# Attention maxima as two rows of the stacked operands; attention copied by ScalarE, inverted by VectorE, scaled and added by GpSimd

**Profiler page.** How to read it: one execution, slowest core, us unless ns; L and a number is a source line. 1 busy time by engine, 2 the same in 40 slices (tenths; PEclk the granted TensorE clock), 3 DMA queues, 4 the chain that set the end, 5 groups by cost and what they waited for, 6 DMA issues and landing times.

```text
span 294.2 us, 6337 instructions
## 1 busy us (share of the span) xinstructions
PE 280.5 (95%) x2336; PEld 217.5 (74%) x2336; DVE 205.6 (70%) x394; ACT 173.2 (59%) x330; POOL 146.1 (50%) x286
## 2 busy tenths in 40 slices
PE   5989799999998999999999999999999999999996
PEld 5776678786876666666666665667998898989985
DVE  7659888469988888888898886717926724632323
ACT  2457978855333887777777786776344354434450
POOL 7894489211100028693668665086589389400000
PEclk9999699999999999999999999999999999999999
DMA  6968658998989705576660000000001000200202
GB/s 200 312 194 245 162 183 259 190 270 256 317 221 336 272 19 164 173 218 220 183 179 3 0 2 1 2 3 0 2 0 54 20 0 6 69 0 0 74 0 71
DMA packets 27310, 35.90 MB, mean 122 GB/s; under 512 B 5184, under 2 KB 16272, under 8 KB 27280
## 3 DMA queue, kind: packets, MB, share of 16 engines
q1 hardware_dynamic: 27184, 35.43, 40.6%
q10 hardware_dynamic: 96, 0.07, 0.1%
HBM read 24.42 MB, written 10.49 MB: 119 GB/s over the span
## 4 chain that ended last, share of the span: by engine, by line
PE 70%; DVE 10%; ACT 6%; issue 5%; POOL 4%; DMA 3%; ACTq 1%; SPq 1%; DVEq 0%; POOLq 0%
PE bank L1227 35%; PE bank L1355 9%; PE bank L1307 9%; PE bank L1330 5%; PE bank L1335 4%; DVE negmax L925 4%; PE bank L1373 3%; DMA halo_x<-in_x 2%; PE bank L1365 2%; PE bank L1244 2%; PE bank L1381 1%; ACTq L401 1%; ACT absd L1104 1%; ACT hid L1101 1%; POOL rstd L639 1%
## 5 line engine op out<-in xcount | busy, mean ns | idle before, releaser
L925 DVE TENSOR_REDUCE negmax<-bank 128x2 f32<-128x512 f32 x128 | 82.0, 683 | 6.9 <-PE bank L1307 6.5
L1137 ACT ACTIVATE probs<-bank 128x512 f32<-128x512 f32 x128 | 66.3, 602 | 30.5 <-PE bank L1335 30.5
L979 DVE TENSOR_TENSOR y_l<-yf,y_h 128x512 fp32r<-128x512 f32 x32 | 24.2, 755 | 38.6 <-ACT yf L1163 38.4
L1160 ACT ACTIVATE y_h<-bank,b1col 128x512 fp32r<-128x512 f32 x32 | 22.0, 689 | 47.7 <-PE bank L1227 47.6
L1227 PE MATMUL bank<-w_h,y_h 128*128 128x256 f32 x128 | 36.8, 288 | 0.4 <-DVE osb L987 0.4
L1227 PE MATMUL bank<-w_l,y_h 128*128 128x256 f32 x128 | 36.2, 283 | 0.0
L1227 PE MATMUL bank<-w_h,y_l 128*128 128x256 f32 x128 | 36.2, 283 | 0.0
L1355 PE MATMUL bank<-probs,vals 128*32 128x256 f32 x512 | 34.3, 385 | 0.0
L1307 PE MATMUL bank<-ks,qs 48*128 48x256 f32 x256 | 32.1, 328 | 1.8 <-DVE negmax L925 0.9
L1307 PEld LDWEIGHTS bank<-ks,qs 48*128 48x128 f32 x256 | 19.3, 184 | 15.9 <-DVE negmax L925 7.7
L1330 PE MATMUL bank<-negrow,pick 48*128 48x512 f32 x128 | 26.1, 403 | 0.6 <-DVE pick L1026 0.6
(11 more groups left out here) (164 smaller groups left out, 602.3 us busy)
## 6 DMA issues: line engine op xcount, KB each, us to landing
xr<-in_x SPq DMA_DIRECT2D x8, 768.0 KB, 7.5
qs<-qk_parts SPq DMA_DIRECT2D x48, 128.0 KB, 3.2
ks<-qk_parts SPq DMA_DIRECT2D x48, 128.0 KB, 3.4
qk_parts<-qk_h SPq DMA_DIRECT2D x16, 256.0 KB, 3.3
qk_parts<-qk_l SPq DMA_DIRECT2D x16, 256.0 KB, 3.7
wraw<-in_L_ffn_fc_q SPq DMA_DIRECT2D x4, 512.0 KB, 4.4
wscale<-in_L_ffn_fc_scales SPq DMA_DIRECT2D x4, 512.0 KB, 6.7
out<-osb SPq DMA_DIRECT2D x16, 128.0 KB, 1.8
```

Of the source, the lines that this page charges most:

```text
L925: eng.tensor_reduce(negmax[:, b % 2, u, v], entry_bank(key)[:, :].rearrange("p (t k) -> p t k", t=NT), AX.X, ALU.max, negate=True).then_in ...
L979: eng.tensor_tensor(y_l[:, p % 2, f], yf[:, n % 2], y_h[:, p % 2, f].bitcast(fp32), ALU.subtract).then_inc(s_y, 1)
L1137: eng.activation(probs[:, n % PBUF], p2[n % 4][:, :], ACT.Exp).then_inc(s_exp, 1)
L1160: eng.activation(y_h[:, p % 2, f], src, ACT.Silu, bias=b1col[:, f:f + 1])
```

**Old kernel.**

- time, median of 2 runs: 296.14 us (295.6 to 296.67)
- profiled execution: 295.91 us, span 294.2 us
- TensorE busy: 280.5 us (95%)
- VectorE busy: 205.6 us (70%)
- ScalarE busy: 173.2 us (59%)
- GpSimd busy: 146.1 us (50%)
- granted TensorE clock: 0.988 of full speed

**Computes.**

```python
h = edge                                        # (8, 256, 256)
x = layernorm(h)
q = einsum(x @ Wq + bq, Wp); k = einsum(x @ Wk + bk, Wp); v = x @ Wv + bv
scores = q @ k.T / sqrt(16)                     # per image and head, 256 x 256
out = softmax(scores) @ v
h = h + out
h = h + 0.5 * (silu(layernorm(h) * gamma + beta) @ w1 + b1) @ w2 + b2)   # sketch; w1, w2 dequantised
```

**Patch.** The negated maxima become two more rows of the stacks: the queries' stack gets the high and the low part of the maxima, by a store to DRAM and a load, and the keys' stack two rows of ones. So `scores_by_key` has one matmul of depth 50 where it had a `pick` matmul and one of depth 48. The exponential is taken over both heads of a unit at once. The transposed outputs of all images but the last are copied out of PSUM by ScalarE, their sums inverted by VectorE from the copy, scaled and added by GpSimd. The first scores run twelve slots ahead, not ten. The transposed maxima enter the ring at slots 1 and 5 of an image, the transposed outputs at slots 3 and 7. The dequantisation steps of GpSimd are spread over other slots, and the stacked loads are 8 transfers where they were 12.

```diff
-    AHEAD = 10
+    AHEAD = 12
-    PBUF = 11
-    OBUF = 6
+    PBUF = 12
+    PARTS = 2
+    STACK = SPLIT + PARTS
+    OBUF = 7
+    LOADS = 8
...
         def neg_after(s):
             b, i = s // UNITS, s % UNITS
-            if s == 1:
-                return (0, 1)
-            if i in (3, 7) and b + 1 < B:
+            if s >= 0 and i in (1, 5) and b + 1 < B:
                 return (b + 1, i // 4)
         def out_after(s):
             b, i = s // UNITS - 1, s % UNITS
-            if b >= 0 and i in ((3, 5) if b < B - 1 else (3, 4)):
-                return (b, i // 4 if b == B - 1 else (i - 3) // 2)
+            if b >= 0 and i in ((3, 7) if b < B - 1 else (3, 4)):
+                return (b, i // 4)
...
+            def stack_ones(r):
+                eng.wait_ge(s_ones[0], 1)
+                for v in range(2):
+                    first = HALF * v + SPLIT
+                    eng.dma_start(ks[first:first + PARTS, r]..., ones[:]...).then_inc(s_ones[1 + r], 16)
+            def store_max(b, half):
+                eng.wait_ge(s_neg, 2 * b + half + 1)
+                eng.dma_start(neg_dram[b, half], negrow[0:MROWS, half].bitcast(fp32)).then_inc(s_negst[half], 16)
+            def load_max(b, half):
+                r, c = (b // 2) % 2, (b % 2) * N
+                eng.wait_ge(s_negst[half], 16 * (b + 1))
+                for v in range(2):
+                    first = HALF * v + SPLIT
+                    src = neg_dram[b, half, HALF * v:HALF * v + 4 * PARTS].rearrange("(a u) n -> a u n", a=PARTS)
+                    eng.dma_start(qs[first:first + PARTS, r, 4 * half:4 * half + 4, c:c + N].bitcast(fp32), src).then_inc(s_maxrow[half], 16)
...
             for s in range(SLOTS):
+                if neg_after(s - 1):
+                    store_max(*neg_after(s - 1))
+                if neg_after(s - 3):
+                    load_max(*neg_after(s - 3))
...
             def add_attention(b, t):
...
+                if b < B - 1:
+                    v = out_s[:, u % 2].rearrange("p (h r) -> p h r", r=OROWS)
+                    eng.wait_ge(s_rec, u + 1)
+                    link(eng.tensor_tensor(att[:, u % 2, :]..., v[:, :, 0:D], recip[:, t]..., ALU.mult))
                 eng.tensor_tensor(h, h, att[:, u % 2, :], ALU.add).then_inc(s_h2, 1)
...
+            def invert_sums(b, t):
+                u = NT * b + t
+                wait_drained(eng, ("out", b, t))
+                if u >= 2:
+                    eng.wait_ge(s_h2, u - 1)
+                eng.reciprocal(recip[:, t], out_s[:, u % 2]...[:, :, D]).then_inc(s_rec, 1)
...
-            def exp_head(n):
+            def exp_slot(s):
...
-                eng.activation(probs[:, n % PBUF], p2[n % 4][:, :], ACT.Exp).then_inc(s_exp, 1)
+                eng.activation(probs[:, n % PBUF:n % PBUF + 2]..., p2[s % 2][:]..., ACT.Exp).then_inc(s_exp, 1)
...
+            def copy_out(b, t):
+                u = NT * b + t
+                wait_entry(eng, ("out", b, t))
+                if u >= 2:
+                    eng.wait_ge(s_h2, u - 1)
+                eng.activation(out_s[:, u % 2], entry_bank(("out", b, t))[:, :], ACT.Copy).then_inc(s_oc, 1)
...
             def scores_by_key(s):
                 if u % 4 == 0:
-                    wait_drained(eng, ("neg", b, u // 4))
+                    eng.wait_ge(s_maxrow[u // 4], 32 * (b + 1))
...
-                for v in range(2):
-                    rows = slice(HALF * v, HALF * v + SPLIT)
-                    eng.matmul(p2[(n + v) % 4]..., pick[rows, u % 4:u % 4 + 1].broadcast_to([SPLIT, P]),
-                               negrow[rows, u // 4].unsqueeze(1).broadcast_to([SPLIT, NT, N]), start=True, stop=False)
                 for t in range(NT):
                     for v in range(2):
-                        rows = slice(HALF * v, HALF * v + SPLIT)
-                        ins = eng.matmul(p2[(n + v) % 4][:, t * N:(t + 1) * N], ks[rows, ...], qs[rows, r, u, c:c + N], start=False, stop=t == NT - 1)
+                        rows = slice(HALF * v, HALF * v + STACK)
+                        ins = eng.matmul(p2[s % 2][:, v, t * N:(t + 1) * N], ks[rows, ...], qs[rows, r, u, c:c + N], start=True, stop=True)
```

More of the change, by code:

```diff
@@ L143, in vit_tower_kernel @@
     probs = at("probs", 43, [P, PBUF, NT * N], fp32)
-    otr_b = at("otr_b", 65, [P, 2, N], fp32)
+    otr_b = at("otr_b", 135, [P, 3, N], fp32)
+    out_s = at("out_s", 131, [P, 2, COLS], fp32)
     otr_a = at("otr_a", 139, [P, 4, N], fp32)
@@ L158, in vit_tower_kernel @@
     nt_l = at("nt_l", 107, [P, 2, KE, COLS], fp32r)
-    yf = at("yf", 57, [P, 2, COLS], fp32)
-    osb = at("osb", 61, [P, 2, COLS], fp32)
+    yf = at("yf", 59, [P, 2, COLS], fp32)
+    osb = at("osb", 63, [P, 2, COLS], fp32)
     y_h = at("y_h", 143, [P, 2, FT, COLS], fp32r)
     y_l = at("y_l", 175, [P, 2, FT, COLS], fp32r)
-    qk_dram = nc.dram_tensor("qk_parts", [PAIRS, 2, 2, E, COLS], fp32).ap()
+    MROWS = HALF + 4 * PARTS
+    neg_dram = nc.dram_tensor("max_parts", [B, 2, MROWS, N], fp32).ap()
+    qk_dram = nc.dram_tensor("qk_parts", [PAIRS, 2, E, 2, COLS], fp32).ap()
     def norms_of(p):
@@ L176, in sem @@
             return ctx.enter_context(nc.semaphore(name))
-        bank = [ctx.enter_context(nc.psum_tensor(f"bank{r}", [P, COLS], fp32)) for r in range(8)]
-        p2 = bank[3:7]
-        av = bank[7]
+        bank = [ctx.enter_context(nc.psum_tensor(f"bank{r}", [P, COLS], fp32)) for r in range(3)]
+        p2 = [ctx.enter_context(nc.psum_tensor(f"slot{r}", [P, 2, COLS], fp32)) for r in range(2)]
+        bank += [p2[r][:, v] for r in range(2) for v in range(2)]
+        av = ctx.enter_context(nc.psum_tensor("av", [P, COLS], fp32))
+        bank.append(av)
         s_scharr = sem("scharr_loaded")
@@ L197, in vit_tower_kernel @@
         s_border = sem("gray_borders_zeroed")
-        s_pick = sem("pick_ready")
+        s_ones = [sem("ones_ready"), sem("ones_stacked0"), sem("ones_stacked1")]
+        s_negst = [sem("max_rows_stored0"), sem("max_rows_stored1")]
+        s_maxrow = [sem("max_rows_stacked0"), sem("max_rows_stacked1")]
+        s_oc = sem("out_rows_copied")
+        s_rec = sem("out_sums_inverted")
         s_band = sem("band_ready")
@@ L350, in vit_tower_kernel, with taken_by_scalar @@
         assert len(entry) == len(entries)
-        drained = {key: n for n, key in enumerate(key for key in entries if key[0] != "neg")}
+        def taken_by_scalar(key):
+            return key[0] == "neg" or key[0] == "out" and key[1] < B - 1
+        drained = {key: n for n, key in enumerate(key for key in entries if not taken_by_scalar(key))}
         ebank, before, held = {}, {}, {}
@@ L372, in wait_drained @@
                 eng.wait_ge(s_neg, 2 * key[1] + key[2] + 1)
+            elif taken_by_scalar(key):
+                eng.wait_ge(s_oc, NT * key[1] + key[2] + 1)
             else:
@@ L378, in wait_room @@
             used = sorted((before[key] for key in keys if before[key]), key=lambda key: entry[key])
-            for kind in (True, False):
-                last = [key for key in used if (key[0] == "neg") == kind][-1:]
+            for kind in ("neg", "out", None):
+                last = [key for key in used if (key[0] if taken_by_scalar(key) else None) == kind][-1:]
                 if last:
@@ L426, in store_qk @@
                 for part, src in enumerate((qk_h, qk_l)):
-                    eng.dma_start(qk_dram[p, op, part, m * P:(m + 1) * P, :], src[:, i, :].bitcast(fp32)).then_inc(s_store[i], 16)
+                    eng.dma_start(qk_dram[p, op, m * P:(m + 1) * P, (1 - part, part)[op], :], src[:, i, :].bitcast(fp32)).then_inc(s_store[i], 16)
             def load_qk(p, m, k):
                 r = p % 2
-                op, slot, v = k // 6, k // 2 % 3, k % 2
-                part = ((0, 1, 0), (0, 0, 1))[op][slot]
+                op, v = k // 4, k % 2
@@ L434, in load_qk @@
                 dst = (qs, ks)[op]
-                first = HALF * v + slot
-                src = qk_dram[p, op, part, m * P:(m + 1) * P, :].rearrange("(u v d) t -> v d u t", v=2, d=D)[v]
-                eng.dma_start(dst[first:first + SPLIT - 2:3, r, m * 4:(m + 1) * 4, :].bitcast(fp32), src).then_inc(s_load[r][m], 16)
+                rows = qk_dram[p, op, m * P:(m + 1) * P]
+                if k // 2 % 2 == 0:
+                    first, last = HALF * v, HALF * v + 2 * D
+                    src = rows.rearrange("(u v d) a t -> v (d a) u t", v=2, d=D)[v]
+                else:
+                    first, last = HALF * v + 2 * D, HALF * v + 3 * D
+                    src = rows[:, 1 - op].rearrange("(u v d) t -> v d u t", v=2, d=D)[v]
@@ new lines, in load_qk @@
+                eng.dma_start(dst[first:last, r, m * 4:(m + 1) * 4, :].bitcast(fp32), src).then_inc(s_load[r][m], 16)
+            def stack_ones(r):
+                eng.wait_ge(s_ones[0], 1)
+                for v in range(2):
+                    first = HALF * v + SPLIT
```

(97 more changed lines are left out.)

25 lines of the change are left out of this document (13 added, 12 removed).

**Effect.** The kernel now needs 3.6% more time.

The changed kernel took 308.29 us (median of 11 runs, 304.37 to 316.09) where the kernel before took 295.58 us: slower, by a ratio of 1.0359 (95% interval 1.0317 to 1.0401). Some executions run in a slower state at a lower granted clock, and every ratio here compares executions without it (seven of these eleven), so it is not the quotient of the medians. The profiled execution of after took 307.59 us, its span is 305.9 us, against 294.2 us before.

A forecast was written before the change was run, and what follows sets the result against it. TensorE and, almost equally, the ring of three PSUM banks to VectorE were taken to bound the loop. At 12.9 to 13.4 us an image, the loop changes by -2 to +1 us: likeliest 294.5 us, range 285.5 to 300.5 us.

The forecast's parts named there:

- The ring: Attention loop: three PSUM banks between TensorE and VectorE keep slot pairs at 3.25 us, despite 14.7 us of pick matmuls removed.
- VectorE's scaling: Attention loop: VectorE loses 0.42 us of scaling for each of 14 outputs, most of it turning into idle time.
- The ends of the loop: Ahead of the loop: two more heads cost VectorE about 2.6 us, most of it given back later.
- the transfers: Start of the loop: first maxima, through DRAM behind stores and weight loads, may hold slots 0 and 4 several us.
- the way to be slower: Slots 0 and 4 held several us, plus the ring's bubbles: about 303 us; chance 0.15 of over 2% slower.

**Why the prediction was wrong.**

The forecast was no change, 294.5 us, in a range up to 300.5 us; the kernel took 308.29 us. The main cause: TensorE stood 10.1 us in the attention loop for transfers that were asked for while the DMA engines were busy with others, 5.0 us for rows of maxima and 5.1 us for stacks of queries and keys, and behind the longer of these waits its granted clock was 0.50 for about 3 us each time (104 to 107, 162 to 165 and 172 to 175 us). Two parts of the change made those waits, and putting them back shows it. With the maxima taken from SBUF by the pick matmul again, and all else changed, the kernel took 301.85 us (ratio 1.017 to before). With the second layer's weights also asked for at slots 23 and 24 again, with GpSimd's spacing of before, it took 296.37 us (0.9996). So of the 3.6% about 1.9 belong to the trip of the maxima through DRAM (net of what leaving out the pick matmuls brings) and 1.7 to the later weights, put back in this order.

**The ring, rightly read.** The prediction said that taking the pick matmuls out of TensorE's stream, 0.23 us a slot and 14.7 us in all, would bring almost nothing, because the ring of three PSUM banks between TensorE and VectorE takes 3.25 us for a pair of slots anyway; it forecast 12.9 to 13.4 us an image. (Over eight images that is -2.7 to +1.3 us against 13.24, not quite the -2 to +1 us that it wrote.) An image of the changed kernel without waits for transfers takes 13.39 us, in pairs of 3.23 and 3.46 us. VectorE stands 0.59 us in the one and 0.83 us in the other, where about 0.65 us in each was forecast and up to 0.2 us more for a reciprocal. And the kernel before without its pick matmuls takes 13.24 us an image, what it took with them, and 0.65% less in all.

**VectorE's scaling, rightly read.** It was said that the 0.42 us that VectorE loses for each transposed output would turn into idle time. VectorE's idle time ahead of its maxima rose from 6.9 to 28.6 us while its busy time fell from 205.6 to 198.6 us. The row of before is:

```profile
L925 DVE TENSOR_REDUCE negmax<-bank 128x2 f32<-128x512 f32 x128 | 82.0, 683 | 6.9 <-PE bank L1307 6.5
```

The 28.6 us also hold the long waits for transfers; with the maxima from SBUF and the weights at their old slots, where there are none, it was 17.9 us. The pairs of slots with an output, 3.49 us before and 3.46 us after, tell it by themselves.

**The ends of the loop, nearly right.** Two more heads ahead of the loop were put at about 2.6 us there, given back later for the most part. The first score matmul by key started 1.3 us later, at 93.5 us, and 0.4 us later, at 92.6 us, without the trip and with the weights in their old place; there the kernel's time came out even.

**The step that failed: the transfers.** In the sum they stood at nothing: the loop was to change by -2 to +1 us, and it grew by 9.7 us. The trip through DRAM was priced as a thing of the first maxima only, at slots 0 and 4, and kept as the way to be slower, at about 303 us with a chance of 0.15. That wait came in part: none at slot 0, 3.24 us at slot 4, 0.55 us at slot 8. But the greater loss lies in the middle of the loop, which the prediction did not look at. There the change puts three things together: 2 MB of weights now asked for at slots 26 and 27, the stacks of the last images at slot 28 and after, and the maxima's store among them. TensorE waited 3.4 us at 160.2 us for stacks that were asked for between the weights and SyncE's wait, and 0.6 us for maxima, whose store took 11.3 us. SyncE waited for that store in order and issued the other stacks some 9 us later; for these TensorE waited 1.7 us at 170.2 us. The move of the weights (the diff above leaves its lines out) was not weighed at all, and it has nothing to do with the maxima: when the maxima were back in SBUF, 4.15 us of waiting for stacks stayed, and went when the weights had their old slots.

**Which property of the transfers it is.** Not the place in one queue alone. With the maxima's transfers issued by ScalarE on its own queue the store still took 5.2 to 7.8 us, and the kernel 313.44 us; with the weights on ScalarE's queue it took 305.26 us. With the bulk of the loop left out, and SyncE's queue as it was, the store took 1.62 us, TensorE waited for no transfer in the loop, and the ratio to before was 0.9955 (0.99 to 1.001; the medians of all executions are 299.4 and 296.87 us). In the changed kernel itself a store took 1.63 us where the DMA share was 0.10, and 11.3 us where it was about 1.0. So what a small transfer costs here depends on how busy the shared DMA engines are when it is issued. The Trainium skill, page "DMA: Bandwidth & Descriptors", section "Issuing engines are not separate DMA queues", states that transfers started by different engines end up on the same 16 DMA engines and interleave. The runs agree, with 5.2 to 8.4 us on a queue of its own.

Left open: the changed kernel with the weights' order alone put back was not run, so how far the two parts make each other worse is not separated; and the weights' order was put back together with GpSimd's spacing. The eight larger loads, with the layout in DRAM that goes with them, keep the DMA engines busy for 45.9% of the span where the twelve took 40.6% for the same bytes; without the trip and with the weights at their old slots they cost no time, but what they add to those two was not run either. The 10.1 us of waits and the slow stretches behind them come to more than the 9.7 us by which the loop grew; where the rest was won back was not taken apart.

**What to carry to other kernels.**

A path through DRAM that replaces work on an engine has to be priced at the busiest moment of the DMA engines, not at its usual latency: here the same store took 1.6 or 11.3 us, and issuing it from ScalarE made the kernel slower still, 313.44 us. Where a diff moves a bulk load by a few slots, look at what is issued next and who needs that first. And removing work from an engine that shows 95% busy can bring almost nothing if a ring of buffers hands its results back and forth (14.7 us of matmuls taken out brought 0.65% of the time here): compare the length of a period with the other engine's part plus one refill.

**What the runs showed of the hardware.**

A wait costs more than its length. Behind 3.24 us of idling TensorE ran 16 matmuls in 1.93 us that take 1.07; behind 4.15 us in the kernel with the pick matmul back, the granted clock was 0.50, the lower of the two levels (1.2 GHz), from 155 to 160 us. The slow stretch did not go by the length of the wait: behind 1.74 us it lasted from 172 to 175 us, and in the kernel without the bulk, behind gaps of 1.14 and 0.30 us, from 96 to 108 us.

One instruction for two heads' exponentials (1024 columns) took 1024 ns where one for a single head (512 columns) took 602 ns, in the row of before:

```profile
L1137 ACT ACTIVATE probs<-bank 128x512 f32<-128x512 f32 x128 | 66.3, 602 | 30.5 <-PE bank L1335 30.5
```

By these durations 64 of the large would save 11.5 us against 128 of the small. ScalarE's busy time on exponentials fell only from 66.3 to 62.4 us: the small ones overlapped, at 518 ns each.

Eight larger loads in place of twelve, with another layout of their data in DRAM, kept the DMA engines busy longer: the same 35.43 MB took 40.6% of the span before and 45.9% with them. Which of the two does it was not separated.
